# A routing phase, its row loads and stores, and the buffers of a first FFN: one rearrangement in a macaron block

**Profile.** The page is one execution under the profiler, slowest core; times in us unless marked ns, Lnnn a source line. Parts: engine busy times, 40 slices in busy tenths (PEclk is TensorE's granted clock), DMA queues, the critical chain, the costliest instruction groups (busy, mean ns, idle before and its releaser), DMA issues.

```text
span 578.0 us, 9043 instructions
## 1 busy us (share of the span) xinstructions
PE 504.6 (87%) x3349; PEld 361.4 (63%) x3372; DVE 417.7 (72%) x778; ACT 232.2 (40%) x390; POOL 137.2 (24%) x145
## 2 busy tenths in 40 slices
PE   0284899999899999989999998999998757899997
PEld 0272577666676666658666675866666644577776
DVE  3668887997976587796478779656878558997752
ACT  0125644333634223372522328152342237656540
POOL 5140012454001224400122440133331100321220
PEclk9976999999999999999999999999999897999999
DMA  8988004000000100010200000035344720003012
GB/s 278 375 334 343 1 0 165 1 1 1 36 18 23 70 0 2 0 38 18 92 0 0 0 0 36 18 127 191 144 185 149 244 75 2 19 36 129 37 56 91
DMA packets 16468, 48.21 MB, mean 83 GB/s; under 512 B 1584, under 2 KB 1840, under 8 KB 14896
## 3 DMA queue, kind: packets, MB, share of 16 engines
q1 hardware_dynamic: 15616, 47.19, 22.2%
q10 hardware_dynamic: 816, 0.54, 0.4%
HBM read 39.33 MB, written 8.39 MB: 83 GB/s over the span
## 4 chain that ended last, share of the span: by engine, by line
PE 65%; DVE 15%; issue 8%; DMA 3%; POOL 3%; SPq 3%; ACT 3%; DVEq 0%; POOLq 0%
PE bank L406 9%; PE bank L724 9%; PE bank L725 9%; PE bank L729 9%; PE bank L408 8%; PE bank L407 8%; DMA route_w<-in_switch_w 3%; SPq L432 2%; PE bank L528 2%; POOL rs L1138 2%; PE bank L559 2%; DVE h_lo L1348 2%; PE bank L577 1%; DVE xt_lo L1359 1%; PE bank L635 1%
## 5 line engine op out<-in xcount | busy, mean ns | idle before, releaser
L724 PE MATMUL bank<-xh,win_hi 128*128 128x512 f32 x300 | 133.7, 446 | 0.0
L725 PE MATMUL bank<-xl,win_hi 128*128 128x512 f32 x300 | 118.1, 394 | 0.0
L1138 POOL TENSOR_TENSOR rs<-ms,neg_half 128x16 f32<-128x16 f32 x16 | 49.8, 3114 | 137.8 <-ACT ms L955 137.8
L729 PE MATMUL bank<-xbf,win_lo 128*128 128x512 bf16 x289 | 80.1, 381 | 1.5
L724 PEld LDWEIGHTS bank<-xh,win_hi 128*128 128x128 f32 x300 | 56.4, 188 | 21.0 <-issue 3.2
L725 PEld LDWEIGHTS bank<-xl,win_hi 128*128 128x128 f32 x300 | 56.5, 188 | 11.1
L1125 POOL TENSOR_TENSOR xa<-xa,b_half 128x512 f32<-128x512 f32 x28 | 38.9, 1404 | 71.5 <-DVE z_lo L1366 39.1
L406 PE MATMUL bank<-w_hi,z_hi 128*128 128x512 f32 x128 | 51.6, 403 | 0.0
L408 PE MATMUL bank<-w_hi,z_lo 128*128 128x512 f32 x128 | 50.1, 391 | 0.0
L407 PE MATMUL bank<-w_lo,z_hi 128*128 128x512 f32 x128 | 49.9, 390 | 0.0
L729 PEld LDWEIGHTS bank<-xbf,win_lo 128*128 128x128 bf16 x312 | 25.5, 98 | 35.5 <-issue 21.3
(11 more groups left out here) (199 smaller groups left out, 1032.1 us busy)
## 6 DMA issues: line engine op xcount, KB each, us to landing
raw<-in_w_in SPq DMA_DIRECT2D x4, 1280.0 KB, 10.4
route_w<-in_switch_w SPq DMA_DIRECT2D x4, 1280.0 KB, 5.4
route_w<-in_switch_w SPq DMA_DIRECT2D x9, 512.0 KB, 16.1
xa<-in_x SPq DMA_DIRECT2D x4, 1024.0 KB, 6.6
route_w<-in_switch_w SPq DMA_DIRECT2D x2, 2048.0 KB, 21.0
out<-x SPq DMA_DIRECT2D x16, 256.0 KB, 2.0
x_dram<-x1p SPq DMA_DIRECT2D x12, 256.0 KB, 2.0
xa<-x_dram SPq DMA_DIRECT2D x3, 1024.0 KB, 5.6
```

The source lines that it names most:

```text
L724: pe.matmul(bank[:], win_hi[:, c, r, k, :], xh[:, k, :], start=(k == 0), stop=False)
L725: pe.matmul(bank[:], win_hi[:, c, r, k, :], xl[:, k, :], start=False, stop=False)
L729: mm = pe.matmul(bank[:], win_lo[:, c, r, k, :], xbf[:, k, :], start=False, stop=(k == KC - 1))
L1138: pool.tensor_tensor(rs[:], ms[:], neg_half[:], ALU.pow).then_inc(s_rs, 1)
```

**Old kernel.**

| what | before |
|---|---|
| time, median of 3 runs | 578.56 us |
| profiled execution: time, and its span | 579.71 us, 578.0 us |
| PE busy | 504.6 us, 87% |
| DVE (VectorE) busy | 417.7 us, 72% |
| ACT (ScalarE) busy | 232.2 us, 40% |
| chain that ended last | PE 65%, DVE 15%, issue 8%, DMA 3% |
| load of one row from `x2_dram` (1,024 KB), issue to landing | 5.6 us, median of 3 |
| ScalarE's norm of row 0, four operations | 2.93 us |
| VectorE's cast `h_hi` in the first FFN, twice a chunk | 0.42 us each |

**Computes.**

```python
x = x + 0.5 * ffn(layernorm(x))
x = x + attn(layernorm(x))
x = x + 0.5 * ffn(layernorm(x))

def ffn(x):                                   # x: (4, 512, 512)
    logits = x.reshape(4, -1) @ switch_w.T + switch_b     # a whole row routes at once, 8 experts
    probs = softmax(logits)
    gate, top_idx = top_k(probs, 2)
    xh = x in 16 heads of 32 features
    h = gelu(xh @ w1[top_idx] + b1[top_idx])              # two experts per row
    o = sum over the two experts of gate * (h @ w2[top_idx] + b2[top_idx])
    return (x + o) @ w3.T + b3
```

**Patch.** In phase 1, row 0 is loaded ahead of the last pieces of the routing weights; row 1 and row 2 are loaded, and row 3 is stored, once the routing matmuls are done. Row 0's transposes stand between the second and third token tile of the routing, and VectorE's `xt_split` of them ahead of `choose`. ScalarE loads the Exp table early and normalises row 1, which VectorE did. GpSimd's bias of row 0 waits for an earlier event. In phase 0, the first FFN uses two sets of hidden buffers, ScalarE makes the second `h_hi` of each chunk, and VectorE's split of `w3` is moved from behind chunk 0 to behind chunk 3.

```diff
--- before.py
+++ after.py
@@ -248,8 +248,14 @@
                 return xa, s_x0, NT - 1
             return xa, s_xa, 16 * f
 
+        def is_first(f):
+            return isinstance(f, int) and f == 0
+
+        def hid_bufs(f):
+            return 2 if is_late(f) or is_first(f) else 1
+
         def hid_set(f, c):
-            return hid1 if is_late(f) and c % 2 else hid0
+            return hid1 if hid_bufs(f) == 2 and c % 2 else hid0
 
         banks = [ctx.enter_context(nc.psum_tensor(f"bank{i}", [P, 512], F32)) for i in range(8)]
         in_bank = banks[0:4]
@@ -483,17 +489,17 @@
             sp.wait_ge(s_rn, normed(FEW + 1))
             chunk_load(x2_dram, 3, B - 1)
             late_weights(2)
+            sp.wait_ge(s_rna, 1)
+            sp.dma_start(xa[:], row_of(x2_dram, 0)).then_inc(s_xa, 16)
             late_weights(3)
             sp.wait_ge(s_y, KC * B)
             late_piece(60, 64)
-            sp.wait_ge(s_rna, 1)
-            sp.dma_start(xa[:], row_of(x2_dram, 0)).then_inc(s_xa, 16)
+            sp.wait_ge(s_rm, 2 * NT)
+            sp.dma_start(xa1[:], row_of(x2_dram, 1)).then_inc(s_xa1, 16)
+            for t in range(NT):
+                store_x2(B - 1, t, x1, job_last(f"A{t}"))
             sp.wait_ge(s_rna, 2)
             sp.dma_start(x1p[:], row_of(x2_dram, 2)).then_inc(s_xa2, 16)
-            for t in range(NT):
-                store_x2(B - 1, t, x1, job_last(f"A{t}"))
-            sp.wait_ge(s_rm, 2 * NT)
-            sp.dma_start(xa1[:], row_of(x2_dram, 1)).then_inc(s_xa1, 16)
             for f in range(B, 2 * B):
                 for t in range(NT):
                     sp.wait_ge(s_obf, job_late(f, f"W{t}") + 1)
@@ -516,6 +522,9 @@
                     if phase == 0 and t == NT - 1:
                         for c in range(KC):
                             t1(0, c, None, False)
+                    if phase == 1 and t == 2:
+                        for c in range(KC):
+                            t1(B, c, B - 1, False)
                     pe.wait_ge(s_rn, normed((LAST if phase == 1 else 0) + t))
                     if phase == 1 and t >= 2:
                         pe.wait_ge(s_rna, t - 1)
@@ -821,10 +830,7 @@
                 out_tile(B - 1, t, last_bank[t], chunks)
             route(1)
 
-            for c in range(KC):
-                t1(B, c, B - 1, False)
-                if c == 1:
-                    logits(1)
+            logits(1)
             hidden(B, 0, B - 1)
             hidden(B, 1, B - 1)
             for f in range(B, 2 * B):
@@ -872,10 +878,8 @@
                     act.wait_ge(s_b1, f + 1)
                 for k in range(TOPK):
                     act.wait_ge(s_h, H_JOBS * f + TOPK * c + k + 1)
-                    if is_late(f) or not (isinstance(f, int) and f == 0 and c == 0):
-
-                        bufs = 2 if is_late(f) else 1
-                        act.wait_ge(s_hl, H_JOBS * f + TOPK * (c - bufs) + k + 1)
+                    if not (is_first(f) and c < 2):
+                        act.wait_ge(s_hl, H_JOBS * f + TOPK * (c - hid_bufs(f)) + k + 1)
                     act.activation(hid_set(f, c)[0][:, k, :], h_bank[k][:], ACT.Gelu,
                                    bias=ffn_set(f)["sel"][1][:, HD:FB]).then_inc(s_gelu, 1)
 
@@ -893,8 +897,8 @@
                 src, hi, _ = hid_set(f, c)
                 if c == 0:
                     act.wait_ge(s_sel[1], f + 1)
-                else:
-                    act.wait_ge(s_ob, job_ffn(f, f"O{c - 1}") + 1)
+                elif c >= hid_bufs(f):
+                    act.wait_ge(s_ob, job_ffn(f, f"O{c - hid_bufs(f)}") + 1)
                 act.wait_ge(s_gelu, H_JOBS * f + TOPK * c + TOPK)
                 act.activation(hi[:, 1, :], src[:, 1, :], ACT.Copy).then_inc(s_hh, 1)
 
@@ -997,11 +1001,14 @@
                 load_table(ACT.Gelu)
                 split_in(0)
                 gelu(0, 0)
+                second_hi(0, 0)
                 gelu(0, 1)
+                second_hi(0, 1)
                 for c in range(KC):
                     z_out(0, c)
                     if c < 2:
                         gelu(0, c + 2)
+                        second_hi(0, c + 2)
 
             table_loads()
             for t in range(1, NT):
@@ -1041,23 +1048,28 @@
                     ins = act.activation(dst, src, ACT.Identity, scale=rstd[:, b, t:t + 1], bias=shift[:, b, t:t + 1])
                 ins.then_inc(s_rna, 1)
 
-            def first_row():
-
-                act.wait_ge(s_yl, KC * B)
-                act.wait_ge(s_xa, 16 * B)
+            def row_norm(f, row, dst):
+
+                src, *loaded = ffn_input(f)
+                if f == B:
+                    act.wait_ge(s_yl, KC * B)
+                else:
+                    act.wait_ge(s_rm, 2 * NT)
+                act.wait_ge(*loaded)
                 for t in range(NT):
-                    act.activation(xn_0[:, t * D:(t + 1) * D], xa[:, t, :], ACT.Identity,
-                                   scale=rstd[:, 0, t:t + 1], bias=shift[:, 0, t:t + 1]).then_inc(s_xn, 1)
+                    act.activation(dst[:, t * D:(t + 1) * D], src[:, t, :], ACT.Identity,
+                                   scale=rstd[:, row, t:t + 1], bias=shift[:, row, t:t + 1]).then_inc(s_xn, 1)
 
             attention(B - 1, lambda c: route_norm(c) if c == 2 else None)
             y_out(B - 1, KC - 1)
             route_norm(NT - 1)
-            first_row()
-
+            row_norm(B, 0, xn_0)
+            load_table(ACT.Exp)
             for c in range(KC):
                 t1_out(B, c)
             route_exp(1)
             load_table(ACT.Gelu)
+            row_norm(B + 1, 1, xnw)
             for c in range(2):
                 gelu(B, c)
                 hidden_hi(B, c, None)
@@ -1174,7 +1186,7 @@
                 for c in range(KC):
 
                     if f == B:
-                        pool.wait_ge(s_obf, job_late(f, f"O{c}") + 1)
+                        pool.wait_ge(s_zh, KC * f + c + 1)
                     elif c in (1, 2) and f + 1 < 2 * B:
                         pool.wait_ge(s_sel[c - 1], f + 2)
                     else:
@@ -1341,8 +1353,8 @@
                     ve.wait_ge(s_gelu, H_JOBS * f + TOPK * c + k + 1)
                     if k == 0 and read_job is not None:
                         ve.wait_ge(s_ob, read_job + 1)
-                    if k == 1 and not (isinstance(f, int) and f == 0):
-                        ve.wait_ge(s_hh, KC * (f - 1) + c + 1)
+                    if k == 1:
+                        ve.wait_ge(s_hh, KC * f + c + 1)
                     else:
                         own.do(ve.tensor_copy(hi[:, k, :], src[:, k, :]))
                     ve.tensor_tensor(lo[:, k, :], src[:, k, :], hi[:, k, :], ALU.subtract).then_inc(s_hl, 1)
@@ -1350,7 +1362,7 @@
             def hidden_lo(f, c):
                 src, hi, lo = hid_set(f, c)
                 for k in range(TOPK):
-                    ve.wait_ge(s_hh, H_JOBS * (f - B) + TOPK * c + KC * (B - 1) + k + 1)
+                    ve.wait_ge(s_hh, H_JOBS * (f - B) + TOPK * c + KC * B + k + 1)
                     ve.tensor_tensor(lo[:, k, :], src[:, k, :], hi[:, k, :], ALU.subtract).then_inc(s_hl, 1)
 
             def xt_split(f, c):
@@ -1472,13 +1484,14 @@
             by_half(0)
             select(0, 0, 1, lambda: gate(0))
             split_hidden(0, 0, None)
-            ve.wait_ge(s_w3h, 1)
-            ve.scalar_tensor_tensor(out=w3_lo[:], in0=w3_raw[:], scalar=0.5, in1=w3_hi[:], op0=ALU.mult,
-                                    op1=ALU.subtract).then_inc(s_w3l, 1)
+            split_hidden(0, 1, None)
             for c in range(KC):
-                job = job_first(f"O{c}")
-                if c < KC - 1:
-                    split_hidden(0, c + 1, job)
+                if c < 2:
+                    split_hidden(0, c + 2, job_first(f"O{c}"))
+                if c == 1:
+                    ve.wait_ge(s_w3h, 1)
+                    ve.scalar_tensor_tensor(out=w3_lo[:], in0=w3_raw[:], scalar=0.5, in1=w3_hi[:], op0=ALU.mult,
+                                            op1=ALU.subtract).then_inc(s_w3l, 1)
                 z_split(0, c, x_bank[c])
             split_in(0)
             for t in range(NT):
@@ -1548,16 +1561,14 @@
                     route_norm(LAST + t - 1)
                 route_var(LAST + t, m)
             route_norm(LAST + NT - 1)
+            for c in range(KC):
+                xt_split(B, c)
             choose(1)
-            xt_split(B, 0)
             select(0, B, 0)
-            for c in range(1, KC):
-                xt_split(B, c)
             by_half(1)
             select(0, B, 1, lambda: gate(1))
             hidden_lo(B, 0)
             hidden_lo(B, 1)
-            normalise(B + 1, 1)
             for f in range(B, 2 * B):
                 for c in range(KC):
                     if f > B:
```

**Effect.** New time over old: 0.9965, so close to no change.

The changed kernel takes 576.71 us (median of 5 runs, 576.11 to 578.47) against 578.95 us for the kernel before: 0.9965 of it, with a 95% interval of 0.9952 to 0.9978. So it is 2.2 us faster, where 571.5 us were forecast. The profiled execution took 576.47 us.

What follows compares the result with a forecast made beforehand. The prediction held that TensorE waits for a chain, in phase 1 from routing through VectorE's choice and weights to the first gelu. Phase 1's 5.9 us and the first FFN's 1.8 us made 7.7, rounded down to 571.5 us (80% range 567.5 to 575.5).

Steps and rivals of the forecast that it cites:

- The routing ends about 2.8 us earlier: Phase 1 routing: shorter first pause and faster matmuls, less the row-0 transposes coming in, end it about 2.8 us earlier.
- the term of 1.1 us: Phase 1 routing: the 114 matmuls behind the first pause speed up by 1.1 us, from 2.97 us against 1.81 later.
- About 2.1 us of the 2.6 should remain behind the routing: Phase 1 behind the routing: low parts leave VectorE's chain, gelu starts 8.6 instead of 10.3 us after; about 2.1 us remain.
- VectorE loses the norm of row 1, worth about 1 us: Phase 1, ahead of VectorE's first z split: the 1.91 us norm of row 1 goes, worth about 1 us.
- The first FFN gives 1.8 us: First FFN: w3 split leaves the gap between chunks, four 0.42 us casts go to ScalarE, chunks overlap; 1.8 us.
- The gains should reach the end: Behind phase 1 and the first FFN: TensorE is nearly full, so the 7.7 us in all should reach the end.
- the forecast's sum of 7.7 us: Whole kernel: 5.9 us from phase 1 and 1.8 us from the first FFN, rounded down for gaps that come back.
- The forecast's strongest way to the other side: Pauses stay, transposes add, row 1's norm holds gelu longer, first FFN returns its gain: near 580.5 us; slower given 0.04.

**Why the prediction was right on the direction and wrong on the size.**

The forecast was 571.5 us, 7.1 us faster than the kernel's first median of 578.56 us. The measured 576.71 us is faster, but by 2.2 us only, and lies outside the forecast's range of 567.5 to 575.5 us.

**The main cause.** In phase 1 the small routing matmuls run out of instructions. TensorE gets them in blocks of about 127 matmuls with their weight loads, one every 3.3 to 3.9 us, and executes a block in about 2 us. 128 more of them made the routing 3.0 us longer and the kernel 3.4 us slower, although 128 execute in 1.97 us. Moving the row transfers out of the way shortened the routing from 15.07 to 12.46 us when it was done alone, and that alone made the kernel 2.8 us faster (575.70 against 578.46 us), by the medians no less than the whole change gave. But the change put 16 transposes into the same stream. They pushed its last six matmuls into a fifth block, which came after a pause of 1.75 us, and the routing took 14.86 us. With eight of the transposes taken out it took 12.67 us. What the transfers gave, the transposes took back.

- **"The routing ends about 2.8 us earlier": it took 0.2 us less.** The step that failed is the size of the pauses. I read them rightly as waits for instructions, but added the terms up one by one: 3.0 us from the first pause and 1.1 us from faster matmuls, less 2.1 us for the transposes, make 2.0 us, and the other 0.8 us of the 2.8 were taken from the later pauses without being priced. The pauses and the matmuls make up one pace, though. With the transfers alone moved, the first pause shrank from 3.95 to 0.87 us and the 114 matmuls behind it ran at full clock, as forecast (1.81 against 2.97 us; mean granted clock 1.00 against 0.58), but the two later pauses grew from 0.29 and 1.62 to 1.62 and 1.91 us: the next block came 3.62 us after the one before it, not sooner than the 3.44 us of the kernel before, so the term of 1.1 us was worth nothing. The pauses took 4.40 us, down from 5.86, and the routing gave 2.6 us instead of 4.1 to 4.9. The transposes, which I priced at 2.1 us by their execution, cost 2.4 us (12.46 to 14.86), near their price but not for its reason: with only eight of them inside, the routing took 12.67 us, and 11.90 us where GpSimd's bias came late as well, so eight cost nothing that can be seen beside the 12.46 us, and the other eight cost a block more. The Trainium skill says on the page "Runtime: NRT & Kernel Launch", section "Instruction fetch mechanics", that an engine's instruction memory is a FIFO refilled in blocks of 16 KiB, or 256 instructions, and that crossing a block's border is mostly hidden. The trace agrees on the size (four transfers, 0.07 MB; 127 matmuls with 127 weight loads); it does not agree that it is hidden here: 4.40 of 14.86 us.
- **"About 2.1 us of the 2.6 should remain behind the routing": 1.0 us remained** (13.48 to 12.47 us from the end of the routing to the first expert product). VectorE did lose the low parts from its chain, and the gelu did come to wait for row 1's norm, as forecast. The mis-sized term is that row's load, which took 6.5 instead of 5.6 us with the stores and row 2's load right behind it, so that gelu started 9.5 us after the routing and not 8.6. The load took 5.6 and 5.5 us in the two kernels where it stands alone, and 6.2 to 6.6 us in the six where those transfers follow it, among them the one that differs from the kernel before in the order of the transfers alone (6.4 us).
- **"VectorE loses the norm of row 1, worth about 1 us": the stretch behind became 0.4 us longer instead.** What I passed over is the one line that lets GpSimd's bias of row 0 start earlier. It then runs beside VectorE's selection of row 1's weights, of which a pair of products grows from 0.75 to 1.86 us and a subtraction from 0.29 to 1.27 us, and TensorE waits 4.00 us for what VectorE does next. With that one line put back, the wait was 1.91 us and the stretch from the first expert product on took 21.13 us, 0.9 us less than before the change: the gain that was forecast. The Trainium skill's page "SBUF — State Buffer", section "Who interferes with whom", says that a VectorE instruction with two inputs from SBUF contends with a GpSimd instruction that reads SBUF, and that one of them blocks. The trace agrees: the pair of products became 1.1 us longer beside an addition of 1.31 us that had begun 0.07 us before it.
- **"The first FFN gives 1.8 us": 1.0 us when done alone** (0.9980 of before, 0.9968 to 0.9992), and 0.8 to 1.0 us in five of six traces, 1.4 us in that of the changed kernel. What this term was made of was not taken apart, so which part of it was too large stays open. The split of w3 now ends last, where the forecast had it, and TensorE waits 1.28 us ahead of its first w3 tile.
- **"The gains should reach the end": right only where nothing behind was in the way.** What the transfers alone gave reached the end in full. Shortening the routing by 2.2 us, with eight transposes moved behind it, gave nothing while the bias stayed early (577.05 us); with the bias late it gave 1.05 us more by the medians than the late bias alone (574.70 against 575.75 us), with intervals that overlap, and 1.4 us by the traces. With the bias early TensorE stood for 4.00 us and then ran at half clock, which took up part of the rest.

The counts agree. From the first routing matmul to where the late pipeline is paced alike, the kernel before took 50.54 us, with the transfers alone 47.95 us, and with the whole change 49.76 us. Of the changed kernel's 2.2 us, about 0.8 us come from there and about 1 us from the first FFN; the remainder is within the intervals. Held against the forecast's sum of 7.7 us, 2.6 us are missing in the routing, 1.4 us behind the first expert product, 1.1 us ahead of it and 0.8 us in the first FFN. The forecast's strongest way to the other side, 580.5 us, named two of these: pauses that stay, and a norm of row 1 that holds gelu longer than the load's median says.

**What to carry to other kernels.**

Where a run of very small matmuls shows pauses that no engine explains, count the instructions between them: if it is the same number each time, the stream of instructions sets the pace. Then faster instructions only lengthen the next pause, and the cost of further ones is a step: work put into a pause fills it (0.31 us were left behind eleven transposes, where 1.62 us stood without them), but it also moves the borders of the blocks, and once the last matmul that somebody waits for falls behind one more border, it costs a whole block's wait. Keep large transfers out of such a stretch, and move work out of it that nobody waits for there: where the 16 transposes stood before, they did not delay the logits. When work on GpSimd is set free to start earlier, look at which VectorE operation it will run beside.

**What the runs showed of the hardware.**

- A block of about 127 matmuls with their weight loads came every 3.3 to 3.9 us with the DMA engines otherwise idle, while they executed in about 1.95 us; the first pause was 3.95 us beside row transfers of some 350 to 430 GB/s, and 0.87 us without them.
- One GpSimd addition of 1.3 us lengthened the VectorE operations beside it by 0.7 to 1.1 us, even a small one: 0.29 us became 1.27 us.
- A load of 1,024 KB took 5.5 and 5.6 us alone, and 6.2 to 6.6 us with stores of 1,024 KB and another load of 1,024 KB issued right behind it.
- What a wait costs TensorE besides itself. Six microseconds from the end of its wait for VectorE's second z split, in the changed kernel, in that with eight of the 16 transposes moved back behind the routing, and in that with GpSimd's bias put back late (windows; us, then busy time and count of PE, PE's weight loads, DVE, ACT and POOL, the granted clock, DMA share, GB/s):

```profile
489.50:495.50 6.00, 5.90 (x27) 3.94 (x27) 5.83 (x13) 3.97 (x7) 0.45 (x1) 0.72 0.00 0
```

```profile
489.50:495.50 6.00, 5.95 (x22) 4.13 (x24) 5.82 (x12) 3.42 (x6) 0.00 (x0) 0.57 0.00 0
```

```profile
488.10:494.10 6.00, 4.36 (x24) 2.87 (x26) 5.83 (x11) 3.29 (x6) 2.32 (x2) 1.00 0.00 0
```

The mean granted clock is the last figure but two (1.00 is 2.4 GHz, and half of it 1.2 GHz). Behind waits of 4.00 us TensorE ran part of the stretch at 1.2 GHz, for longer in the second kernel; behind a wait of 1.91 us it ran at 2.4 GHz throughout.
